# Input rows on a second DMA queue, and the first attention entered after one head pair

## What was changed

The input rows and the identity (`C_POW:C_ALL`) are loaded by ScalarE's queue, as its first instruction, and no longer by SyncE's. VectorE does the layer norm before the first fold. TensorE makes one pair's queries and two pairs' keys, then the scores of two units, then `NEXT_JOBS` (`q:1 lk:1`); `lq:1` and `lv:0` go into turn 0, and the value jobs to turns 2 to 5. ScalarE does the jobs of `NEXT_JOBS` between the first two exponentials. VectorE's folds and lo parts of turns 0 to 3 have an order of their own (`FOLD_AT_UNIT`), and its scaling of three constants moves to turn 3.

```diff
-FIRST_JOBS = "lk:0 lq:0 lk:1 k:0 lq:1 x:0 k:1 q:0 q:1 lv:0"
-FIRST_BANKS = (2, 3, 4, 0, 5, 1, 6, 7, 2, 3)
-
-FOLD_LATER = "lk:1 lq:1"
-JOBS_AT = {0: "v:0 lv:1 v:4 k:2", 1: "v:2", 2: "v:6", 3: "q:3 q:2", 5: "k:3", 7: "lo:0", 8: "lo:1", 9: "k:4",
+FIRST_JOBS = "lk:0 lq:0 x:0 k:0 q:0 k:1"
+NEXT_JOBS = "q:1 lk:1"
+EARLY_BANKS = (2, 3, 1, 0, 4, 5, 6, 7)
+
+JOBS_AT = {0: "k:2 lq:1 lv:0", 1: "lv:1", 2: "v:0", 3: "v:2 q:2", 4: "v:4", 5: "v:6 q:3", 6: "k:3", 7: "lo:0", 8: "lo:1", 9: "k:4",
            11: "q:4", 12: "v:1", 13: "v:3 v:7", 14: "k:5", 15: "q:5", 17: "k:6 q:6", 20: "v:5 iv:0", 22: "k:7",
            23: "q:7", 24: "iw:0"}
+FOLD_FIRST, FOLD_NEXT = "lk:0 lq:0 k:0 q:0", "k:1"
+FOLD_AT_UNIT = {0: "q:1 k:2", 1: "lk:1", 2: "lv:0 lq:1", 3: "lv:1"}
...
+def folds_at(w):
+
+    if w in FOLD_AT_UNIT:
+        return jobs_in(FOLD_AT_UNIT[w])
+    return [f for f in jobs_at(w - 1) if f[0] not in BY_ACT]
...
             in_half(wki, T["w_ipa"][:, 0:ID0], 0, "in_ik0")
-            sp.dma_start(cst[:, C_POW:C_ALL], T["cst"][:, C_POW:C_ALL]).then_inc(Z["in_cst"], 16)
             in_half(wq, T["w_qo"][:, 0:ID0], 0, "in_q0")
...
             for w in range(LEAD0):
                 scores(w)
+            for f in jobs_in(NEXT_JOBS):
+                job(f)
             for w in range(UNITS0):
                 turn0(w)
...
+            act.dma_start(cst[:, C_POW:C_ALL], T["cst"][:, C_POW:C_ALL]).then_inc(Z["in_cst"], 16)
             act.wait_ge(Z["in_down0"], 16)
...
             for f in jobs_in(FIRST_JOBS):
                 job_part(f)
-            for w in range(LEAD0):
-                exp0(w)
+            exp0(0)
+            for f in jobs_in(NEXT_JOBS):
+                job_part(f)
+            exp0(1)
...
-            dve.wait_ge(Z["in_down0"], 16)
-            dve.wait_ge(Z["in_down"], 16)
-            alpha = down_all[:, L_ALPHA:L_ALPHA + 4]
-            link(v.tensor_scalar(alpha, alpha, 1.0 / RANK, None, ALU.mult))
-            dve.wait_ge(Z["down_t_done"], 1)
-            v.tensor_tensor(down_st[:, :, :], down[:, 2:4, :], down_t[:, :, :].bitcast(F32), ALU.subtract).then_inc(Z["parts_done"], 1)
...
-            job_part(DVE_FIRST[0])
             dve.wait_ge(Z["in_cst"], 16)
             ln_stats(lambda t: x_in[:, t, :], ln_var[0])
             ln_apply(lambda t: x_in[:, t, :], ln_rstd[0], xn_ready[0])
 
-            for f in DVE_FIRST[1:]:
+            alpha = down_all[:, L_ALPHA:L_ALPHA + 4]
+            dve.wait_ge(Z["in_down0"], 16)
+            dve.wait_ge(Z["in_down"], 16)
+            link(v.tensor_scalar(alpha, alpha, 1.0 / RANK, None, ALU.mult))
+            for f in jobs_in(FOLD_FIRST):
                 job_part(f)
+            dve.wait_ge(Z["down_t_done"], 1)
+            v.tensor_tensor(down_st[:, :, :], down[:, 2:4, :], down_t[:, :, :].bitcast(F32), ALU.subtract).then_inc(Z["parts_done"], 1)
             for w in range(LEAD0):
                 row_max(w)
-            for f in jobs_in(FOLD_LATER):
+            for f in jobs_in(FOLD_NEXT):
                 job_part(f)
-            dve.wait_ge(Z["in_csr"], 16)
...
             for w in range(UNITS0):
                 if w % 2 == 0:
                     copy0_even(w)
                 if w + LEAD0 < UNITS0:
                     row_max(w + LEAD0)
-                for f in jobs_at(w - 1):
+                for f in folds_at(w):
                     job_part(f)
+                if w == 3:
+                    dve.wait_ge(Z["in_csr"], 16)
...
```

More of the change, by code:

```diff
@@ L106, in jobs_at @@
     return jobs_in(JOBS_AT.get(w, ""))
-JOBS = jobs_in(FIRST_JOBS) + [f for w in range(UNITS0) for f in jobs_at(w)]
+JOBS = jobs_in(FIRST_JOBS) + jobs_in(NEXT_JOBS) + [f for w in range(UNITS0) for f in jobs_at(w)]
 JOB = {f: m for m, f in enumerate(JOBS)}
 BY_ACT = ("v", "x")
-DVE_FIRST = [f for f in jobs_in(FIRST_JOBS) if f[0] not in BY_ACT and f not in jobs_in(FOLD_LATER)]
-DVE_JOBS = DVE_FIRST + jobs_in(FOLD_LATER) + [f for w in range(UNITS0) for f in jobs_at(w) if f[0] not in BY_ACT]
+def folds_at(w):
+    if w in FOLD_AT_UNIT:
+        return jobs_in(FOLD_AT_UNIT[w])
+    return [f for f in jobs_at(w - 1) if f[0] not in BY_ACT]
+DVE_JOBS = jobs_in(FOLD_FIRST) + jobs_in(FOLD_NEXT) + [f for w in range(UNITS0) for f in folds_at(w)]
 ACT_JOBS = [f for f in JOBS if f[0] in BY_ACT]
@@ L121, in job_bank @@
 def job_bank(m):
-    return FIRST_BANKS[m] if m < len(FIRST_BANKS) else 4 + m % 4 if m < MID_JOBS else 4 + m % 2
+    return EARLY_BANKS[m] if m < len(EARLY_BANKS) else 4 + m % 4 if m < MID_JOBS else 4 + m % 2
 def last_job(bank):
@@ L1450, in _ @@
             ln_apply(lambda t: x_in[:, t, :], ln_rstd[0], xn_ready[0])
-            for f in DVE_FIRST[1:]:
+            alpha = down_all[:, L_ALPHA:L_ALPHA + 4]
[3 more added lines that the diff above has]
+            for f in jobs_in(FOLD_FIRST):
                 job_part(f)
+            dve.wait_ge(Z["down_t_done"], 1)
+            v.tensor_tensor(down_st[:, :, :], down[:, 2:4, :], down_t[:, :, :].bitcast(F32), ALU.subtract).then_inc(Z["parts_done"], 1)
             for w in range(LEAD0):
                 row_max(w)
-            for f in jobs_in(FOLD_LATER):
+            for f in jobs_in(FOLD_NEXT):
                 job_part(f)
-            dve.wait_ge(Z["in_csr"], 16)
-            v.tensor_scalar(cst[:, C_XQ:C_XK], cst[:, C_XQ:C_XK], SCALE1, None, ALU.mult)
-            ew_k = cst[:, C_EW:C_EW + 3 * NODES].rearrange("p (c n) -> p c n", n=3)[:, :, 1]
-            v.tensor_scalar(ew_k, ew_k, SCALE1, None, ALU.mult)
             for w in range(UNITS0):
@@ L1466, in _ @@
                     row_max(w + LEAD0)
-                for f in jobs_at(w - 1):
+                for f in folds_at(w):
                     job_part(f)
+                if w == 3:
+                    dve.wait_ge(Z["in_csr"], 16)
+                    v.tensor_scalar(cst[:, C_XQ:C_XK], cst[:, C_XQ:C_XK], SCALE1, None, ALU.mult)
+                    ew_k = cst[:, C_EW:C_EW + 3 * NODES].rearrange("p (c n) -> p c n", n=3)[:, :, 1]
+                    v.tensor_scalar(ew_k, ew_k, SCALE1, None, ALU.mult)
                 j, rest = divmod(w, 4)
```

## The program it belongs to

```python
# x (8, 256, 128), ctx (8, 512, 96)
x = x + tanh(g_xattn[0]) * xattn0(layernorm(x), ctx, ...)   # 16 heads of 64, LoRA of rank 32
x = x + tanh(g_ffn[0])   * moe(layernorm(x), W1, W2, Wr)     # 8 experts, top 2
x = x + tanh(g_xattn[1]) * xattn1(layernorm(x), ctx, ...)   # 8 heads of 16
x = x + tanh(g_ffn[1])   * nodes(layernorm(x), ...)          # 6 nodes, each an attention

def xattn0(x, context, ...):
    q_in = x @ Wq + x @ q_down @ q_up * alpha
    k_in = org_ctx @ Wk + org_ctx @ k_down @ k_up * alpha    # the first 508 rows of the context
    v_in = org_ctx @ Wv + org_ctx @ v_down @ v_up * alpha
    out = attention(q_in, k_in, v_in) + attention(q_in, ipa_ctx @ Wk_ipa, ipa_ctx @ Wv_ipa)   # the last 4 rows
    return out @ Wo + bo + out @ o_down @ o_up * alpha
```

## The kernel as it stood

| what | value |
|---|---|
| median of 3 runs | 282.37 us (282.11 to 285.84) |
| the profiled execution's own time | 283.91 us |
| its span, slowest core (all cores 277.1 to 282.1) | 282.1 us |
| TensorE matmuls busy | 251.0 us (89%) |
| VectorE busy | 201.7 us (71%) |
| ScalarE busy | 179.8 us (64%) |
| GpSimd busy | 96.5 us (34%) |
| chain that ended last, share of TensorE | 73% |
| chain that ended last, share of the DMA `cst<-in_cst` | 3% |

### Profiler output for the unedited kernel

How to read it: one execution, slowest core, us unless ns; L and a number is a source line. 1 busy time by engine, 2 the same in 40 slices (tenths; PEclk the granted TensorE clock), 3 DMA queues, 4 the chain that set the end, 5 groups by cost and what they waited for, 6 DMA issues and landing times.

```text
span 282.1 us, 5906 instructions; the slowest of 8 cores (277.1 to 282.1 us)
## 1 busy us (share of the span) xinstructions
PE 251.0 (89%) x2037; PEld 195.2 (69%) x2037; DVE 201.7 (71%) x495; ACT 179.8 (64%) x507; POOL 96.5 (34%) x152
## 2 busy tenths in 40 slices
PE   8496999999999997999988987499998989898980
PEld 5164656667767575999965865387887878787860
DVE  3478578858677647975548776958787888888754
ACT  2133585677463616578848665867787879898750
POOL 4169830450000196994010001005344443526001
PEclk9866899999999999998899999759999999999997
DMA  6992000000025198500000000000000000000000
GB/s 119 246 313 63 3 0 1 2 0 0 2 67 231 39 338 274 219 2 0 2 1 0 2 0 3 0 2 0 2 2 2 2 0 2 1 2 2 0 2 20
DMA packets 3084, 13.91 MB, mean 49 GB/s; under 512 B 528, under 2 KB 1008, under 8 KB 2672
## 3 DMA queue, kind: packets, MB, share of 16 engines
q1 hardware_dynamic: 3056, 13.54, 16.0%
HBM read 13.41 MB, written 0.13 MB: 48 GB/s over the span
## 4 chain that ended last, share of the span: by engine, by line
PE 73%; DVE 13%; ACT 4%; issue 4%; DMA 3%; SPq 1%; POOL 1%; POOLq 0%; DVEq 0%; ACTq 0%
PE ps L897 10%; PE ps L909 9%; PE ps L698 6%; PE ps L934 6%; PE ps L681 6%; PE ps L670 5%; PE ps L805 5%; PE ps L786 3%; DMA cst<-in_cst 3%; DVE r_nm L1592 2%; PE ps L595 2%; PE ps L607 2%; PE ps L975 2%; DVE w L1598 2%; DVE parts L1605 2%
## 5 line engine op out<-in xcount | busy, mean ns | idle before, releaser
L1224 ACT ACTIVATE pq<-ps,r_nm 128x256 f32<-128x256 f32 (+1 forms) x112 | 56.0, 511 | 4.9 <-DVE r_nm L1592 3.3
L897 PE MATMUL ps<-kpad,parts 128*128 128x256 f32 (+1 forms) x224 | 47.0, 330 | 4.7 <-DVE kpad L1701 2.5
L1592 DVE TENSOR_REDUCE r_nm<-ps 128x2 f32<-128x512 f32 (+1 forms) x64 | 43.5, 684 | 9.4 <-PE ps L897 9.2
L909 PE MATMUL ps<-cst,pq 128*128 128x128 f32 x256 | 40.2, 280 | 6.2 <-DVE w L1598 5.1
L1112 ACT ACTIVATE pq<-ps,nm 128x508 f32<-128x508 f32 x32 | 22.0, 687 | 27.1 <-DVE nm L1419 27.0
L909 PEld LDWEIGHTS ps<-cst,pq 128*128 128x128 f32 x256 | 29.9, 143 | 11.6 <-issue 6.0
L897 PEld LDWEIGHTS ps<-kpad,parts 128*128 128x128 f32 x224 | 32.0, 197 | 7.9 <-issue 7.6
L520 POOL TENSOR_SCALAR kpad<-k_hi 32x256 fp32r<-32x256 f32 x40 | 16.0, 400 | 45.2 <-ACT k_hi L1251 42.4
L1230 ACT COPY w<-ps 128x512 f32<-128x512 f32 x32 | 18.9, 589 | 12.3 <-PE ps L909 11.6
L1598 DVE COPY w<-ps 128x512 f32<-128x512 f32 x32 | 21.9, 685 | 3.5 <-PE ps L909 3.5
L1224 ACT ACTIVATION_READ_ACCUMULATOR pq<-ps,r_nm 128x1 f32 x112 | 23.2, 207 | 0.0
(11 more groups left out here) (237 smaller groups left out, 537.8 us busy)
## 6 DMA issues: line engine op xcount, KB each, us to landing
raw<-in_raw SPq DMA_DIRECT2D x1, 3840.0 KB, 21.8
w<-in_w1T SPq DMA_DIRECT2D x1, 2048.0 KB, 8.4
w<-in_w2T SPq DMA_DIRECT2D x1, 2048.0 KB, 9.6
probs<-in_up SPq DMA_DIRECT2D x2, 512.0 KB, 9.4
w_qo<-in_w_qo SPq DMA_DIRECT2D x2, 256.0 KB, 8.3
w_qo<-in_w_qo SPq DMA_DIRECT2D x1, 512.0 KB, 11.6
w_kvc<-in_w_kv SPq DMA_DIRECT2D x2, 192.0 KB, 7.1
w<-in_w_ipa SPq DMA_DIRECT2D x2, 192.0 KB, 8.2
```

The lines of the kernel that those rows point to most:

```text
L897: last = mm(ps[:, score_bank(i, u), nk * n:nk * n + nk], qs[:, g, 128 * t:128 * t + 128], all_keys(r, part, 4 * g + j), start=(part == 0), ...
L909: last = pe.transpose(ps[:, 2 + u % 2, 128 * n:128 * n + 128], pq[:, at % 4, 128 * n:128 * n + 128], ident)
L1224: last = a.activation(pq[:, place % 4, nk * n:nk * n + nk], ps[:, score_bank(i, u), nk * n:nk * n + nk], ACT.Exp, bias=r_nm[:, t, h:h + 1] ...
L1592: v.tensor_reduce(r_nm[:, t, 4 * g + at[0]:4 * g + at[-1] + 1], ps[:, score_bank(i, u), :].rearrange("p (n k) -> p n k", n=len(at)), AX.X, ...
```

## On the chip

The edit cost 2.1% of the run time.

The changed kernel takes 289.33 us (median of 4 runs, 288.70 to 290.05) where the kernel before takes 282.85 us beside it: a ratio of 1.0208, 95% interval 1.0141 to 1.0275. It is slower by 2.1%; 4.8 us less had been forecast.

A forecast was written before the change was run, and what follows sets the result against it. TensorE was taken to bound the first attention, with every later stage hanging on it. Gains of 2.8 us (entry) and 3.2 us (clock), less 1.2 us for moved products, gave -4.8 us: 282.4 to 277.6 us, 8 in 10 between 274.8 and 280.8.

The forecast's parts named there:

- The entry comes forward: Start of the kernel: input rows on a second queue bring first scores near 17 us, against 19.8, gaining 2.8 us.
- the copy: Before the first scores: a copy, counted beside the 0.75 us query fold, was put at about 1.1 us.
- TensorE stays busy from then on, at full clock, for another 3.2 us: From 13 us on: pair 1's queries and a fold product fill idle time; full clock before the units, 3.2 us more.
- Two products moved behind the first turn: First attention: two low-rank products move behind the first turn at 0.64 us each, giving 1.2 us back.
- What is lost or won there reaches the end: First attention, second unit's transposes to end: TensorE never idles, so a microsecond sooner ends about one sooner.
- The strongest way to a slower kernel: Units 0 to 3: folds between row maxima stall TensorE on exponentials, clock 0.55 some 9 us longer; 284 us.

## Looking back

### Why the prediction was wrong

The main cause of the loss is the place of the folds in VectorE's list, a fold being the instruction that adds a low-rank product to its weight. TensorE works through its jobs in order, and in turns 1 to 4 of the first attention (a turn is one unit's transposes, a later unit's scores and the jobs put there) it stood three times: at a low-rank product whose bank was free only when VectorE had folded an older product out of it (2.8 us), at the first values, whose weight was not folded yet (1.6 us), and at the first product of probabilities and values, whose bank still held queries without their lo part (1.6 us). With nothing changed but VectorE's order, so that the folds came when TensorE needed them, the kernel took 283.6 us, 1.0052 of the kernel before, where the changed kernel takes 289.3 us or 1.0208. With another bank for those queries as well it took 282.65 us, 1.0008 of before.

- **The entry comes forward: right, with errors that cancel.** Forecast were first scores near 17 us and 2.8 us gained; they start at 17.2 instead of 19.9 us on the slowest cores, and the first transposes come 3.0 us sooner on the median core (20.2 for 23.2 us). But the query weights landed at 12.2 us and not near 11, and the queries took 2.1 us and not 1.7; the copy made up for it with 0.43 instead of 1.1 us, and the keys with some 1.6 instead of 2.3 us. That these cancelled was luck.
- **TensorE stays busy from then on, at full clock, for another 3.2 us: this step failed.** The queries of pair 1 and a fold product did fill the old idle time, and the slowest core had a granted clock of 1.00 up to 25 us. Then came the waits: 6.3 us of idle time between the first and the tenth unit's transposes, where the kernel before had 0.05, and a clock of 0.50 from 30 to 35 us. The low clock was not saved but moved; before it was 0.55 from 23.3 to 30.5 us, afterwards 0.68 on the mean from 24.9 to 40.75 us. The error was to count TensorE's work alone and to take VectorE's folds as done in time, though its list has the fold of `lk:1` behind the fourth row maximum, and the kernel gives the low-rank product `lv:1` the bank of `lk:1`. The 3.2 us were also read from one core: in the profiled execution of the kernel before, four of the eight cores had a clock of 1.00 between the first and the tenth transposes, the others 0.87 to 0.93.
- **Two products moved behind the first turn: too small.** 1.2 us were counted, 1.57 us measured (`lq:1` takes 1.10 us, as it did in the kernel before, and not 0.64: it is two matmuls, and the product that it was priced by is one).
- **What is lost or won there reaches the end: right within about half a microsecond.** The first attention's sum comes 7.0 us later on the median core (109.7 for 102.7 us; 3.0 us were won up to the first transposes and 9.3 lost from there to the tenth), and the kernel takes 6.5 us more.
- **The strongest way to a slower kernel** named folds and lo parts between the row maxima, and put the time at 284 us; slower by over 2% got 4 chances in 100. It had the right engine and the wrong wait: TensorE stood at jobs that need a fold or a bank, which nothing in the units can pass, more than at exponentials, and this cost more than the clock (6.3 us of idle time; some 1.0 us, by subtraction, for the clock). It deserved a price worked out from VectorE's list.

TensorE did not go around the waiting job: the exponential of the third unit was done at 23.7 us, its transposes stood behind `lv:1` in the list and came at 28.4 us. The Trainium skill, "PSUM — Partial Sum Buffer", section "Engine vs sequencer instructions", says that the queues of the other engines are strict first in, first out, and that matmuls start and complete in program order; the trace agrees, with 2.83 us.

Neither the load nor contention is the cause. With the load alone the kernel took 281.8 us (0.9991 of before, 0.9952 to 1.0030); with the new order alone 290.8 us (1.0318), with the same three waits. A subtraction on VectorE that runs beside GpSimd in the changed kernel was slowed from 0.4 to 1.7 us; moved out of its way it took 0.43 us, and the kernel still 288.2 us.

Why not even the repaired order gains on the kernel before is seen in the traces, but no run takes it apart. With folds and bank repaired, the first transposes come 4.4 us sooner on the median core (18.8 for 23.2 us), but from there to the tenth unit's transposes it takes 3.4 us longer (25.3 for 21.9 us), and the first attention's sum comes when it came before (102.6 for 102.7 us). The clock in that stretch is 1.00 on all eight cores, so the low clock is not what is lost. The idle time rose from 0.05 to 2.5 us, in waits for an exponential, lo parts and a copy of values; the busy time rose by 1.3 us on the median core, and by some 2 us against the cores that had full clock before, of which the two moved products are 1.57 us. One of the waits, that for the copy of values, stands behind VectorE's scaling of constants, which the change moved into turn 3 and whose first instruction took up to 2.1 us there (0.15 us in the changed kernel, 0.15 to 2.1 in the kernel before, ahead of the turns); a list without it there was not run.

### What to carry to other kernels

When work is spread over the turns of a loop, write the lists of all engines side by side and check for each job who must have read its bank and who must have made its weight: a job that comes early in TensorE's list gains little if its fold stands late in VectorE's. Moving one late fold alone sent part of the wait to the next one (2.8 us gone, 1.6 grown to 3.2; 286.1 us), while the whole list in the order of need took 283.6 us. In this kernel an entry 3 us earlier paid nothing where the engines that feed TensorE could not follow from its first turns.

### What the runs showed of the hardware

A subtraction of two SBUF operands (128x256) on VectorE took 1.23 to 2.14 us on the eight cores where it overlapped GpSimd's own subtraction of 2.34 to 2.37 us, and 0.43 us when it ran before it. The Trainium skill, "SBUF — State Buffer", section "Who interferes with whom", says that a VectorE instruction with two SBUF inputs contends with a GpSimd instruction that reads SBUF; the trace agrees, with these numbers.

The input rows (193 KB) land 3.7 us after their issue on ScalarE's queue, as its first transfer, and 7.2 us after it as the eighth on SyncE's. What SyncE's queue carries meanwhile takes longer from issue to landing: 9.0 instead of 7.1 us for the key weights (median of their two halves), 4.5 instead of 3.2 us for the second part of the down factors. Up to the first transposes 223 GB/s arrived on the slowest core in both kernels: the second queue changed who comes first more than how much arrives.
